# Embedding the first group from masked strip sums, and reading the second FFN scale row back later

### Which function is being tuned?

```python
pooled = x.reshape(Bb, Cc, n, K, n, K).sum(axis=(3, 5))      # x: (32, 12, 224, 224), K = 16, n = 14
out = jnp.einsum('bcij,ce->bije', pooled, channel_weights)   # channel_weights: (12, 192)
h = jnp.concatenate([out.reshape(Bb, n * n, EMBED), txt], axis=1)
h = h + _attn(_layernorm(h, axis=-1), ...)
h = h + _ffn(_layernorm(h, axis=-1), ...)
# _ffn: two linear layers with weights sf * sign(W - mean(W)), sf = mean(abs(W), axis=1)
```

### What does the change do?

Scale row: SyncE still writes the column out in the same place, but waits for it and issues the copy back seven entries further down its list, ahead of `lat_copy` of the third group.

First group: `pT` isn't used for it. GpSimd builds a mask (`lane8`), VectorE reduces it to three 112 x 14 masks and multiplies each strip's 14 sums by its patch row's mask, which gives 112 x 560 blocks (`first_rows`), zero elsewhere. ScalarE's queue loads the 12 x 192 matrix with each row repeated for 14 partitions (`first_cw`, four DMAs). TensorE sums over the strips: ten float32 matmuls over 112 partitions, two for a tile, in place of five f32r ones. The second group's transfers and the weights now wait for the last strip sums of the first. The split of `cwr` stands behind the first group's sums instead of ahead of them. The other groups go through `pT` as before.

```diff
--- before.py
+++ after.py
+        first_rows = [sgf[0:TT, t * W:(t + 1) * W] for t in range(XTILES)]
+        first_cw = alb[0:TT, :, :].rearrange("p c n -> p (c n)")[:, 0:XTILES * D]
+        first_cw = first_cw.rearrange("p (t n) -> p t n", t=XTILES)
+        lane8 = hs[1][0:TT, 0:CH8 * NP_].rearrange("p (c i) -> p c i", c=CH8)
+        lanes = hs[1][0:TT, CH8 * NP_:(CH8 + 3) * NP_].rearrange("p (v i) -> p v i", v=3)
...
-        CONST = 9
+        CONST = 11
...
             def tokens_out(st, d):
...
-                if st.has(d):
-                    if not st.first(d):
...
+                if st.has(d) and not st.first(d):
...
             def load_second(st, d, t):
...
-                        sp.wait_ge(pT_in, 64)
+                        sp.wait_ge(pool_done[XTILES - 1], 1)
...
             def load_weights(st, d, part):
...
-                    sp.wait_ge(pT_in, 64)
+                    sp.wait_ge(pool_done[XTILES - 1], 1)
...
+
+            def ffn_scale_rows(st, d):
+
+                if st.first(d):
                     sp.wait_ge(row_dma, 32)
                     sp.dma_start(sf2r[:, :], row.partition_broadcast(TT)).then_inc(row_dma, 16)
...
             def head(at):
-                tokens_out(at[0], 0)
...
                 decay_out(at[4], 0)
                 text_in(at[5], 0)
+                ffn_scale_rows(at[0], 0)
                 lat_copy(at[2], 0)
...
             nc.gpsimd.memset(cws[:, :], 0.0).then_inc(set_z, 1)
+            nc.gpsimd.memset(lane8, 0.0).then_inc(set_p, 1)
+            for v in first_rows:
+                nc.gpsimd.memset(v, 0.0)
...
+            nc.gpsimd.affine_select(out=lane8, in_=lane8, compare_op=ALU.not_equal, fill=1.0, base=0,
+                                    pattern=[[-NP_, CH8], [-1, NP_]], channel_multiplier=1).then_inc(set_p, 1)
...
             for p in (0, 32, 64):
                 act.dma_start(cws[p:p + C, :], cw).then_inc(cw_in, 16)
+            half = TT // 2
+            for t, p0, p1, c0 in ((0, 0, TT, 0), (1, 0, half, CH8), (1, half, TT, 0), (2, 0, TT, 4)):
+                n = (p1 - p0) // NP_
+                act.dma_start(first_cw[p0:p1, t, :], cw[c0:c0 + n, :].unsqueeze(1).broadcast_to([n, NP_, D])).then_inc(cw_in, 16)
...
             def head(at):
                 load_w_in(at[0], 0)
-                token_high(at[0], 0)
                 split_high(at[0], 0)
...
             def head(at):
-                token_low(at[0], 0)
                 tokens(at[0], 0, 0)
...
-            dve.wait_ge(cw_in, 48)
+            dve.wait_ge(set_p, CONST)
+            for v, c0, c1 in ((0, 0, CH8), (1, 0, CH8 // 2), (2, CH8 // 2, CH8)):
+                i = nc.vector.tensor_reduce(lanes[:, v, :], lane8[:, c0:c1, :].rearrange("p c i -> p i c"), AX.X, ALU.add)
+            then(i)
+            for t in range(XTILES):
+                pool_first(t)
+                dve.wait_ge(pool_done[t], 1)
+                for b, v in (((0, 0),), ((0, 1), (1, 2)), ((1, 0),))[t]:
+                    dst = first_rows[t][:, b * LP:b * LP + IT].rearrange("p (i j) -> p i j", j=NP_)
+                    i = tt(dst, pooled[0][:, t, :].unsqueeze(1).broadcast_to([TT, NP_, NP_]),
+                           lanes[:, v, :].unsqueeze(2).broadcast_to([TT, NP_, NP_]), ALU.mult)
+            i.then_inc(pl_done, 1)
+            dve.wait_ge(cw_in, 112)
             then(cp(cwr[:, :], cws[:, :]))
             tt(cwr[64:64 + C, :], cws[64:64 + C, :], cwr[64:64 + C, :].bitcast(fp32), ALU.subtract).then_inc(cw_ready, 1)
-            for t in range(XTILES):
-                pool_first(t)
...
             def embed(st, d, t):
 
                 if st.has(d):
+                    if st.first(d):
+                        if t == 0:
+                            pe.wait_ge(cw_ready, 1)
+                            pe.wait_ge(pl_done, 1)
+                        parts_in = (0, 1) if t < 2 else (1, 2)
+                        for k in parts_in:
+                            i = mm(tile_out(EMB, t), first_rows[k][:, t * TT:(t + 1) * TT], first_cw[:, k, :],
+                                   start=k == parts_in[0], stop=k == parts_in[1])
+                        if t >= NT - 2:
+                            i.then_inc(emb_done, 1)
+                        return
```

More of the change, by code:

```diff
@@ L408, in tokens_out @@
             def tokens_out(st, d):
-                if st.has(d):
-                    if not st.first(d):
-                        for t in range(XTILES):
-                            sp.wait_ge(pool_done[t], st.count(d)).then_inc(passed, 1)
-                    if st.reached(d - 1):
-                        highs, lows = st.count(d - 1, 2), st.count(d - 1)
+                if st.has(d) and not st.first(d):
+                    for t in range(XTILES):
+                        sp.wait_ge(pool_done[t], st.count(d)).then_inc(passed, 1)
+                    if st.reached(d - 2):
+                        highs, lows = st.count(d - 2, 2), st.count(d - 1)
                         sp.wait_ge(ph_done, highs).then_inc(passed, 1)
@@ L421, in tokens_out @@
                         p1 = half if (t, b) == (1, 0) else TT
-                        if st.first(d):
-                            sp.wait_ge(pool_done[t], 1)
                         dst = pT[c0:c0 + (p1 - p0) // NP_, LP * b:LP * b + IT].rearrange("c (i j) -> c i j", j=NP_)
@@ L665, in _ @@
             nc.gpsimd.memset(spread, 1.0).then_inc(set_p, 1)
-            pool.wait_ge(set_p, 5)
+            pool.wait_ge(set_p, 6)
+            nc.gpsimd.affine_select(out=lane8, in_=lane8, compare_op=ALU.not_equal, fill=1.0, base=0,
+                                    pattern=[[-NP_, CH8], [-1, NP_]], channel_multiplier=1).then_inc(set_p, 1)
             for m in (ident, identb):
@@ L672, in _ @@
                                     pattern=[[1, ET * 128]], channel_multiplier=-R3).then_inc(set_p, 1)
-            pool.wait_ge(set_p, 8)
+            pool.wait_ge(set_p, 10)
             nc.gpsimd.affine_select(out=spread, in_=spread, compare_op=ALU.is_ge, fill=0.0, base=R3 - 1,
@@ L1015, in token_high @@
             def token_high(st, d):
-                if st.has(d):
-                    act.wait_ge(pT_in, st.count(d, 64))
-                    if st.reached(d - 1):
+                if st.has(d) and not st.first(d):
+                    act.wait_ge(pT_in, st.count(d - 1, 64))
+                    if st.first(d - 1):
+                        act.wait_ge(set_z, 3)
+                    else:
                         act.wait_ge(emb_done, st.count(d - 1, 2))
-                    else:
-                        act.wait_ge(set_z, 3)
                     a(pTr[0:C, :], pT[0:C, :], ACT.Copy).then_inc(ph_done, 1)
@@ L1641, in pool_rows @@
                     dve.wait_ge(x_add[t][XQ - 2], st.count(d - 2, 16))
-                    if t == 0 and st.reached(d - 2):
-                        dve.wait_ge(pT_in, st.count(d - 2, 64))
+                    if t == 0 and st.reached(d - 3):
+                        dve.wait_ge(pT_in, st.count(d - 3, 64))
                     v = xs[st.slot(d)][:, t, :].rearrange("p (r j k) -> p j r k", r=K // XQ, j=NP_)
@@ L1647, in token_low @@
             def token_low(st, d):
-                if st.has(d):
-                    dve.wait_ge(ph_done, st.count(d, 2, 1))
+                if st.has(d) and not st.first(d):
+                    dve.wait_ge(ph_done, st.count(d - 1, 2, 1))
                     tt(pTr[32:32 + C, :], pT[0:C, :], pTr[0:C, :].bitcast(fp32), ALU.subtract).then_inc(pl_done, 1)
@@ L2312, in embed @@
                 if st.has(d):
+                    if st.first(d):
[9 more added lines that the diff above has]
+                        return
                     if t == 0:
-                        pe.wait_ge(ph_done, st.count(d, 2))
+                        pe.wait_ge(ph_done, st.count(d - 1, 2))
                         pe.wait_ge(pl_done, st.count(d))
-                        if st.first(d):
-                            pe.wait_ge(cw_ready, 1)
                     i = mm(tile_out(EMB, t), pTr[:, t * TT:(t + 1) * TT], cwr[:, :], start=True, stop=True)
```

### Where does the old version spend its time?

One profiled execution on the slowest core, in us unless ns is written; L12 is line 12 of the kernel. 1 busy time (PEld: TensorE's weight loads), 2 busy tenths in 40 slices (PEclk: granted clock), 3 DMA queues, 4 the chain that ended last, 5 costly groups with the idle time before them and its releaser, 6 DMA issues.

```text
span 863.8 us, 17109 instructions
## 1 busy us (share of the span) xinstructions
PE 752.4 (87%) x5600; PEld 723.9 (84%) x5600; DVE 662.7 (77%) x1588; ACT 489.3 (57%) x861; POOL 506.4 (59%) x702
## 2 busy tenths in 40 slices
PE   0057869999699999999999999999999999999864
PEld 0056858989699999999999999999999999998663
DVE  5587686977488898889888889888898889665643
ACT  0223443456366666666666666666666666566754
POOL 3205383777468586758586766767685836354332
PEclk9996999999799999999999999999999999999987
DMA  9878888899787878686978787877786622210101
GB/s 249 232 197 206 160 171 169 185 177 113 169 169 159 178 158 177 150 173 152 168 172 149 176 151 168 147 164 152 172 164 139 127 71 59 57 59 9 27 21 39
DMA packets 66713, 123.85 MB, mean 143 GB/s; under 512 B 15824, under 2 KB 29844, under 8 KB 66660
## 3 DMA queue, kind: packets, MB, share of 16 engines
q0 software_dynamic: 16128, 50.59, 37.1%
q1 hardware_dynamic: 49440, 70.99, 29.9%
q10 hardware_dynamic: 1092, 1.61, 0.8%
HBM read 110.45 MB, written 10.08 MB: 140 GB/s over the span
## 4 chain that ended last, share of the span: by engine, by line
PE 58%; DVE 15%; DMA 14%; issue 6%; ACT 2%; POOL 2%; SPq 1%; DVEq 0%; ACTq 0%; POOLq 0%
PE ps L2448 11%; PE ps L2359 10%; DVE xm L1758 5%; DMA alb<-alpha_scratch 4%; PE ps L2253 4%; PE ps L2256 4%; PE ps L2255 4%; PE ps L2254 4%; DMA xs<-in_x_dram 4%; PE ps L2257 4%; PE ps L2269 3%; PE ps L2482 3%; DVE hs L1709 3%; DMA alpha_scratch<-al 2%; DVE parts L1611 2%
## 5 line engine op out<-in xcount | busy, mean ns | idle before, releaser
L691 POOL TENSOR_TENSOR hs<-hs,sz 128x548 f32<-128x548 f32 x96 | 142.9, 1490 | 122.5 <-DVE hs L1709 98.2
L1161 ACT ACTIVATE sg<-ps,biasp,sfp 128x560 bf16<-128x560 f32 x192 | 147.9, 812 | 49.6 <-PE ps L2472 49.3
L1709 DVE TENSOR_TENSOR_SCAN hs<-alb,ps 128x274 f32<-128x274 f32 x192 | 134.8, 714 | 47.1 <-PE ps L2257 33.2
L2253 PE MATMUL ps<-xh,win_h 128*128 128x274 f32 x416 | 135.6, 326 | 25.7 <-DVE hs L1709 17.3
L2359 PE MATMUL ps<-wout,y 128*112 128x192 f32 x900 | 155.1, 326 | 0.0
L2359 PEld LDWEIGHTS ps<-wout,y 128*112 128x112 f32 x900 | 144.3, 177 | 0.3
L2256 PE MATMUL ps<-xh,win_s 128*128 128x274 f32 x416 | 123.2, 296 | 0.0
L2255 PE MATMUL ps<-xh,win_l 128*128 128x274 f32 x416 | 123.1, 296 | 0.0
L2254 PE MATMUL ps<-xl,win_h 128*128 128x274 f32 x416 | 123.1, 296 | 0.0
L2257 PE MATMUL ps<-xl,win_s 128*128 128x274 f32 x416 | 122.4, 294 | 0.0
L683 POOL DMA_DIRECT2D xs<-in_x_dram x126 | 110.3, 953 | 19.0 <-DMA xs<-in_x_dram 10.0
(11 more groups left out here) (203 smaller groups left out, 1563.4 us busy)
## 6 DMA issues: line engine op xcount, KB each, us to landing
xs<-in_x_dram POOLq DMA_DIRECT2D x126, 392.0 KB, 6.8
alb<-alpha_scratch SPq DMA_DIRECT2D x96, 274.0 KB, 4.9
xs<-in_x_dram SPq DMA_DIRECT2D x51, 392.0 KB, 6.7
alpha_scratch<-al SPq DMA_DIRECT2D x16, 205.5 KB, 6.5
out_dram<-ot SPq DMA_DIRECT2D x16, 168.0 KB
lat<-lat SPq DMA_DIRECT2D x16, 140.0 KB, 6.8
h<-in_x_dram SPq DMA_DIRECT2D x5, 392.0 KB, 7.2
xn<-in_x_dram SPq DMA_DIRECT2D x4, 392.0 KB, 7.8
```

The lines of the kernel that those rows point to most:

```text
L691: tt(hs[j % 2][:, :], hs[j % 2][:, :], sz[j % 2][:, :], ALU.mult).then_inc(gate_done[j // 2], 1)
L1161: i = a(sg[:, j % 3, k, :].rearrange("p (b n) -> p b n", b=2), ps[:, HID[j]:HID[j] + 2, 0:WH], ACT.Sign, scale=sfp[:, k, j:j + 1], bias=bi ...
L1709: nc.vector.tensor_tensor_scan(hs[j % 2][:, b * LP:(b + 1) * LP], alb[:, j % 3, b * LP:(b + 1) * LP], ps[:, U[j][b], 0:LP], 0.0, ALU.mult, ...
L2253: mm(dst, w_h[:, m], hi[:, 0, cols], start=True, stop=False)
```

### How long did it take before?

| | |
|---|---|
| median of 3 runs | 857.5 us (854.66 to 857.95) |
| the profiled execution's own time | 865.41 us |
| span of the profile | 863.8 us |
| busy: PE, DVE, POOL, ACT | 87%, 77%, 59%, 57% |
| PE busy from 400 to 600 us | 197.50 of 200 us |
| PE busy from 260 to 400 us | 138.17 of 140 us |
| DMA share from 24 to 28 and from 28 to 32 us | 0.80, 0.43 |

### What was predicted before the run?

The prediction took TensorE as busy nearly all the time from 260 us on, so earlier stalls removed shift everything behind them. From 857.5 us it took 2.5 (first group) and 5.5 (scale row): 849.5 us, range 844 to 855 us.

### What happened to the run time?

The kernel now needs 0.67% more time.

The changed kernel takes 865.32 us (median of 16 runs, 859.74 to 871.15), the kernel before 858.18 us (16 runs, 854.27 to 862.83). The ratio on record is 1.0067, 95% interval 1.0043 to 1.0091: the change makes the kernel slower by 0.67%, some 6 us.

A forecast was written before the change was run, and what follows sets the result against it.

The forecast's parts named there:

- pieces behind it (weights landing, the split of the weights) may take back one: Behind the first group's embedding: input weights landing and their split may take back one of about 3.5 us saved, leaving 2.5.
- the prediction's own way to a slower kernel: Earlier second-group and pixel transfers push back input weights and decay transfers, 4 us each beyond savings: 865 us; slower: chance 0.07.
- The embedding's sum, 8.0 us down to 4.4 us: First group, from last strip sums at 24.07 us to matmuls ending at 32.05: 8.0 us becomes 4.4, about 3.5 saved.
- 0.163 us for a float32 matmul and twice that for an engine that had been idle: First group's embedding on TensorE: warm price 0.163 us, doubled after idling, 2.6 us for eight matmuls before the first addition.
- the masks: First group's embedding, VectorE: three added masking multiplies of about 0.28 us each on the same path.
- The split of the matrix: First group's embedding: VectorE work added on the same path, some 0.6 us.
- GpSimd's longer list: First group: VectorE starts about 0.4 us later behind GpSimd's longer list of constants.
- The scale row: SyncE's 9.49 us wait goes, decay transfer issues earlier; TensorE idle 8.35 of 40 us, clock up to 4 us; 5.5 counted.
- the decay transfer that was to come ten microseconds earlier: Scale row: the transfer behind SyncE's 9.49 us wait, 11.74 us on the chain, would be issued ten microseconds earlier.

### Why was the prediction wrong?

The forecast was 849.5 us, faster by about 9 us; the kernel got slower, to 865.32 us, ratio 1.0067.

**The main cause.** The change has ScalarE's queue load the 12 x 192 matrix with each row repeated for 14 partitions: four small DMAs, 336 rows of 768 bytes, 0.26 MB, issued in the first 6 us. ScalarE's queue loads the input weights next. With the repeated rows ahead of them the weights' last piece landed at 42.2 us, and ScalarE began to split the weights then, where it had begun at 30.7 us; the first transposes moved from 43.65 to 52.29 us. At 182 us of the kernel before, where the fourth group's decay store is issued, the changed kernel was still 6.0 us behind, and without the four DMAs it was 4.8 us ahead. From 260 to 400 us TensorE is busy 138.17 of 140 us in both kernels, so what is late there stays late. The changed kernel without these four DMAs (the first group's image tokens then come out as zero) took 856.99 us, ratio to before 0.9958; with them the ratio is 1.0067. They cost 1.1% (0.7 to 1.5% by the two intervals), about 9 us. Added alone to the kernel before, as a load that nothing reads, they cost 0.87% (0.49 to 1.25%); there it was the transfer of the strip sums that took longer, 8.45 us in place of 5.22.

**The step that failed: "pieces behind it (weights landing, the split of the weights) may take back one".** That one microsecond was 11.5: the split of the weights began so much later than before. The prediction listed what VectorE, GpSimd and TensorE would do anew, and no line for the new DMAs. They look small: one strip tile's quarter, 392 KB, is more than all of them. But from 2 to 26 us the DMA engines were busy all the time before, and the queue in which the load stands is that of the weights. By the packets' records the load's rows were still moving up to 22.3 us, 102 of the 336 after 16 us, though they had been issued by 5.6 us.

**Why 0.26 MB can hold up 1.6 MB for so long** is argued, not shown. All DMA engines together would move it in about 1 us at the 265 GB/s of the changed kernel from 16 to 24 us. The load doesn't simply keep the weights waiting for their turn either: ScalarE issued them 1.1 us later than before, and their large packets started at 19.8 us in both kernels. It is their end that came late, at 34.5 us for the last large packet, against 26.9. With the second group's transfers held back until the weights had landed, nothing but ScalarE's queue moved from 28 to 32 us, and the DMA engines were busy 52% of the time on average, which is what one sees when some have work left and others have none. The Trainium skill, DMA: Bandwidth & Descriptors, "Why a DMA increments its semaphore by 16 and not by 1", says that a DMA is split over the largest number of engines, up to 16, that divides the slowest dimension of both sides, and that on the queues of SyncE and ScalarE these are the lowest-numbered ones. By that page of the Trainium skill the four DMAs, whose source has 8, 4, 4 and 8 rows outermost, use 8, 4, 4 and 8 engines, and an estimate from the page is 56 of the 336 rows on each of the first four engines, 28 on each of the next four, and none on the other eight. The idle share from 28 to 32 us agrees with it, but the profile's tables don't tell which engine a packet went to, and no run here laid the same rows out over all 16.

**The second group's earlier transfers** were the prediction's own way to a slower kernel: they would crowd out the input weights, others would crowd out the decay transfers, and the kernel would end at 865 us. That it did end at 865.32 us is chance, as these transfers don't do it. They matter only on top of the load. Alone in the kernel before they made no difference that can be told (ratio 1.002, 0.9984 to 1.0056, weights split from 31.11 us). In the changed kernel without the load they did no visible harm either. With the load in place, they prolong what it began: holding them back brought the last weights from 42.2 to 34.5 us and the kernel to 858.43 us, ratio 0.9981. So the loss needs the load, and could also be avoided by giving the weights a free run behind it.

**The embedding's sum, 8.0 us down to 4.4 us,** was too small in two terms. The prediction took 0.163 us for a float32 matmul and twice that for an engine that had been idle, 2.6 us for eight. The twelve rows of 1.95 us that this price came from are twelve instructions, and the trace counts two for each float32 matmul: the new group has 20 instructions for ten matmuls. Doubling the price was right: without the load the instructions start 0.32 us apart until 30.2 us, and 0.163 us apart from then on. The sixteen ahead of the first addition took 4.84 us. The Trainium skill, FP8 and Floating Point Precision, "TensorE Precision Notes", says that true FP32 takes four passes through the array; the trace agrees, as 2 x 0.163 = 0.326 us for 192 columns is close to four times 192 / 2.4 GHz, 0.320 us. The other term is the masks: three multiplies of 0.28 us were counted, 0.84 us, but the code has four, which took 0.36 + 0.64 + 0.36 = 1.36 us on the chain. The split of the matrix was sized right (0.54 us for 0.6). GpSimd's longer list let VectorE begin its sums at 11.22 us instead of 9.51, but the waits for pixels took nearly all of that back: without the load the last strip sums ended 1.1 us later than before, and the masks between them are 1.0 us of it. All together the first addition started at 31.09 us without the load, 1 us earlier than before and not 3.5.

**The scale row** came out in the direction forecast, and smaller. Alone it gave 0.36% (0.06 to 0.66%), about 3 us, where 5.5 us had been forecast. Beside the first group's part no gain could be told: the first group's part alone has the ratio 1.0054 (1.0013 to 1.0095), and with the late readback added it is 1.0067 (1.0043 to 1.0091). The term came from one profiled execution whose stall was large. From the fourth decay store to the fifth it had 55.3 us; the four other traced kernels with the readback in its old place had 48.8, 50.1, 50.0 and 46.9 us, and the four with the late readback 44.1, 46.7, 48.7 and 52.0 us. The means are 50.2 and 47.9 us, 2.3 us apart, though each kernel differs in its head as well. The mechanism came out in part. SyncE's wait of 9.49 us behind the write is on the chain of no kernel with the late readback. But the decay transfer that was to come ten microseconds earlier stays on the chain of the changed kernel with 11.90 us, and of its two variants, with the second group's transfers held and without the load, with 14.42 and 14.80 us, and in all three the readback itself is on the chain, for 6.3 to 6.8 us. And in the kernel before with the early transfers only, whose readback is in its old place, neither the wait nor that decay transfer is on the chain from 200 to 240 us, and TensorE is busy 35.8 of these 40 us. So the 31.7 us of the one trace of before overstate what there was to gain.

**Do the parts add up?** The row's part alone and the first group's part alone make 0.9964 x 1.0054 = 1.0018, and the whole change measured 1.0067. The intervals allow the gap of 0.5%, and no more can be said of it. The change without the load, 0.9958, is close to the row's part alone, 0.9964, so masks, float32 matmuls and earlier transfers together neither gained nor lost anything that can be told.

### What carries over to other kernels?

A new load needs its line in the sum even when it is small and early: ask which queue it stands in, what that queue carries next, and whether the next thing is waited for. In a packet count by size, split by queue before naming what the packets are; two transfers can have rows of the same length. When a small transfer stands ahead of a large one, compare the landing of the large one's last piece, not its issue. A stall read from one execution is one draw of a quantity that varies from run to run, so its size should be discounted, above all when that execution is slower than the median. And the count behind a row of float32 matmuls is of instructions, two for each matmul here, so the price of one matmul is that of two instructions.

### What did the runs show of the hardware?

The granted clock of a window can be read only from the trace's first clock entry on. A stretch without an entry counts as 1.00, and the first entry stands at 55.4 us in the kernel before and at 31.7 us in the changed kernel.

```profile
40.00:48.00 8.00, 2.10 (x10) 1.78 (x10) 2.91 (x8) 1.17 (x2) 1.53 (x4) 1.00 1.04 269
```

```profile
48.00:56.00 8.00, 2.10 (x10) 1.78 (x10) 4.37 (x10) 1.17 (x2) 0.00 (x0) 0.50 1.01 223
```

```profile
99.04 0.97 PE ps L2292 x10
```

The first line is of the kernel before, by windows (TensorE's busy time and count stand after the length of the stretch, the granted clock third from the end); the second is the same of the changed kernel, and the third is from the changed kernel's chain of waits, at a granted clock of 1.00. Ten transposes take 2.10 us in the kernel before at a shown clock of 1.00, the same 2.10 us in the changed kernel at 0.50, the lower of the two levels (1.2 and 2.4 GHz), and 0.97 us later on. So the first 1.00 is the lack of an entry, and TensorE worked at the lower level there. The starts of single instructions say the same. In the kernel before, those of the projections follow each other every 0.23 us up to 55.2 us and every 0.13 us from 55.45 us. In the changed kernel the float32 matmuls' follow every 0.32 us up to 31.4 us and every 0.163 us from 31.7 us. Both turn at the first entry. The line of these matmuls has both paces in its shortest and median duration (ns, minimum, median and maximum):

```profile
L2342 PE MATMUL ps<-alb,sg x20: 326/527/630, 27.2 to 32.5; 112*112 112x192 f32 x20
```

The level has a part in how the lateness goes on. After their first transposes, the kernel before gets the upper level at 55.4 us, the changed kernel at 65.8 us, after its idle stretch of 19.4 us, and the kernel before with the load alone at 62.4 us. In that last one the transposes were 4.4 us late and the upper level 7.0 us. What this alone is worth wasn't measured.
